# A two-layer graph network on 8 cores: shared sum banks, wider chain steps, fewer whole pieces and reordered opening loads

### What is the reference?

```python
# x: 4096 x 128, adj: 4096 x 4096 (weighted, sparse, diagonal set), all f32
h = relu(layernorm(x))
agg = adj @ h
msg = relu(agg @ W_msg.T + b_msg)
gi, gh = msg @ W_ih.T + b_ih, h @ W_hh.T + b_hh
r, z = sigmoid(gi_r + gh_r), sigmoid(gi_z + gh_z)
n = tanh(gi_n + r * gh_n)
x = x + (1 - z) * n + z * h
h = relu(layernorm(x))
norm = ||h||  (per node)
cos = beta * (h @ h.T) / (norm @ norm.T + 1e-7)
P = softmax(cos + (1 - adj) * -1e9, axis=1)
x = x + P @ h
```

### Which lines change?

Whole are now chunk 0, the first six pieces of chunk 1 and the last two of all. The first four loads of the own chunk go to the mask ring, where they serve as pieces first and as masks later, and are interleaved with four node groups instead of three; the ring takes the loads after them. The maxima are taken in another order; the low and high halves of the first activations, and x + h0, go by chunk and are made among the pieces of chunk 1 and later. The GRU's message, hn and in products are written to the bank that held the chunk's sums, not to the banks GB and GA. `STEP` is wider, with tables of its own for the first chunk and the last but one. ScalarE evaluates one Exp at the start.

```diff
-WHOLE = 2
+WHOLE, FIRST_WHOLE = 2, 6
 VALS, HALF_BANK = D + 4, 256
-GROUPS = ((0, 4), (4, 12), (12, 32))
+GROUPS = ((0, 4), (4, 12), (12, 20), (20, 32))
+MAX_ORDER = (1, 8, 9, 10, 11, 2, 12, 13, 14, 15, 3, 4, 5, 6, 7)
+HALVES_ORDER = (3, 4, 5, 6, 7, 0, 1, 2)
+LOW_HALVES_AT = {18: 3, 20: 4, 22: 5, 24: 6, 25: 7, 26: 0, 27: 1, 28: 2}
...
+FIRST_STEP = {
+    "h turned": -3, "hT": -2, "sums taken": 0, "msg product": 2, "msgT": 3, "r, z and hn products": 4,
+    "r, z and hn": 5, "reset part": 5, "in product": 7, "candidate's argument": 8, "candidate": 9, "kept part": 10,
+    "gru turned": 12, "residual": 13, "centred": 14, "norms": 14, "invert": 15, "h1": 17, "keys turned": 19,
+    "keys high": 20, "keys low": 20, "norms kept": 15,
+}
 STEP = {
...
+    "h turned": -3, "hT": -2, "sums taken": 0, "msg product": 2, "msgT": 3, "r, z and hn products": 4,
+    "r, z and hn": 5, "reset part": 5, "in product": 6, "candidate's argument": 7, "candidate": 8, "kept part": 9,
+    "gru turned": 10, "residual": 11, "centred": 12, "norms": 12, "invert": 13, "h1": 15, "keys turned": 16,
+    "keys high": 17, "keys low": 17, "norms kept": 13,
+}
...
+    "h turned": -3, "hT": -2, "sums taken": -1, "msg product": 1, "msgT": 1, "r, z and hn products": 2,
+    "r, z and hn": 3, "reset part": 3, "in product": 4, "candidate's argument": 5, "candidate": 6, "kept part": 7,
+    "gru turned": 8, "residual": 8, "centred": 9, "norms": 9, "invert": 10, "h1": 11, "keys turned": 13,
+    "keys high": 13, "keys low": 13, "norms kept": 10,
 }
...
-ADD, EXP, WEIGH, MASK_LEAD = 1, 2, 6, 5
...
+    mx = sb("own_max_in_two", [P, H, CH])
+    m_bc = mx[:, 1, :]
...
@@ -127,9 +149,8 @@
     nT = sb("nT", [P, CH])
     dT = sb("dT", [P, CH])
 
...
@@ -171,6 +193,7 @@
...
         load, half = n * H // Q, n % (Q // H)
-        return ring[:, load % RING, H * half:H * (half + 1), :]
+        home = mring if load < MRING else ring
+        return home[:, (load - MRING) % RING, H * half:H * (half + 1), :]
...
-            if i >= RING:
...
                         if n < NPC:
-                            sp.wait_ge(s_mx, max(n, 1))
+                            sp.wait_ge(s_mx, MAX_ORDER.index(n) + 1)
...
+        for m in range(len(GROUPS)):
+            load_nodes(m)
+            load_mask(m)
+        for i in range(MRING, MRING + RING):
+            load(i)
+        for s in range(Q // H * RING, LAST + 1):
...
-            if i == Q // H * RING - 1:
+            if s == Q // H * RING + 3:
                 sp.dma_start(wT[:, :, :], w_in).then_inc(s_w, 16)
-            for g in range(NCH):
+            for g in range(MRING, NCH):
...
+        act.wait_ge(s_id, 2)
+        nc.scalar.activation(warm[:, :], ident[:, 0:1], ACT.Exp).then_inc(s_warm, 1)
...
+        def h0_high(g):
+            act.wait_ge(s_h0, R * (g + 1))
...
-            nc.scalar.activation(msgT[:, :], GB, ACT.Relu, bias=bias[:, 0:1]).then_inc(s_msg, 1)
+            nc.scalar.activation(msgT[:, :], CHAIN[g % 2], ACT.Relu, bias=bias[:, 0:1]).then_inc(s_msg, 1)
...
+        def h0_low(g):
+            dve.wait_ge(s_h0hi, HALVES_ORDER.index(g) + 1)
+            nc.vector.scalar_tensor_tensor(out=h0_lo[:, nodes(g), :], in0=h0[:, nodes(g), :], scalar=1.0 / A_SCALE,
...
+        def x_plus_h0(g):
+            dve.wait_ge(s_h0, R * (g + 1))
...
+            if g < MRING:
+                dve.wait_ge(s_agg, Q // H * (g + 1))
...
-        for n in range(1, NPC):
+        for n in MAX_ORDER:
             own_max(n)
-            if n == 4:
-                x_plus_h0(0)
-                x_plus_h0(1)
-            if n == 8:
-                x_plus_h0(2)
-            if n == 12:
-                for m in range(len(GROUPS)):
-                    h0_low(m)
         max_over_tiles()
         for s in range(NPC - AHEAD, LAST + 1):
             n = s + AHEAD
+            if s in LOW_HALVES_AT:
+                h0_low(LOW_HALVES_AT[s])
...
                 low(n)
+            if s in AT["sums taken"]:
+                x_plus_h0(AT["sums taken"][s])
...
         def aggregate(n):
             c, k = n // NPC, n % NPC
             slot = splits(n) % SPLIT
-            if c == 1 and k == 0:
-                pe.wait_ge(s_h0lo, len(GROUPS))
+            if c == 1 and k % (R // H) == 0:
+                pe.wait_ge(s_h0lo, HALVES_ORDER.index(k * H // R) + 1)
+            if c == 2 and k == 0:
+                pe.wait_ge(s_h0lo, NCH)
             if k == 0 and c >= 2:
-                pe.wait_ge(s_aggT, c - 1)
+                pe.wait_ge(s_t, c - 1)
...
-                pe.wait_ge(s_t, g)
+                pe.wait_ge(s_z, g)
...
-            if g:
-                pe.wait_ge(s_kl, g)
-            else:
+            if g == 0:
                 pe.wait_ge(s_w, 16)
-            product(GB, 0, aggT[:, :]).then_inc(s_msgps, 1)
+            product(CHAIN[g % 2], 0, aggT[:, :]).then_inc(s_msgps, 1)
...
-            pe.wait_ge(s_t, NCH)
+            pe.wait_ge(s_kl, NCH - 1)
...
         def candidate(g):
-            pe.wait_ge(s_z, g + 1)
-            product(GA, 3, msgT[:, :]).then_inc(s_nps, 1)
+            pe.wait_ge(s_qn, g + 1)
...
-            pe.wait_ge(s_qn, g + 1)
+            if g:
+                pe.wait_ge(s_kl, g)
```

More of the change, by code:

```diff
@@ L30 @@
 NORM_INV_MAX = 0.7071
-STEP = {
[L33 to L36, removed]
+FIRST_STEP = {
[4 more added lines that the diff above has]
+}
+STEP = {
+    "h turned": -3, "hT": -2, "sums taken": 0, "msg product": 2, "msgT": 3, "r, z and hn products": 4,
[3 more added lines that the diff above has]
+}
+LAST_BUT_ONE_STEP = {
+    "h turned": -3, "hT": -2, "sums taken": -1, "msg product": 1, "msgT": 1, "r, z and hn products": 2,
+    "r, z and hn": 3, "reset part": 3, "in product": 4, "candidate's argument": 5, "candidate": 6, "kept part": 7,
+    "gru turned": 8, "residual": 8, "centred": 9, "norms": 9, "invert": 10, "h1": 11, "keys turned": 13,
+    "keys high": 13, "keys low": 13, "norms kept": 10,
 }
@@ L44 @@
 SPACING = 3
-ADD, EXP, WEIGH, MASK_LEAD = 1, 2, 6, 5
+ADD, EXP, WEIGH, MASK_LEAD = 1, 2, 6, 3
 TAIL = NT - 2 * R
@@ L50, with steps @@
 TAIL_WEIGH = (2, 3, 4, 7, 10, 11, 12, 13)
+def steps(g):
+    return FIRST_STEP if g == 0 else LAST_BUT_ONE_STEP if g == NCH - 2 else STEP
 def tile_slots():
@@ L56, in tile_slots @@
     for t in range(TAIL):
-        s = max(s + SPACING, NPC * (t // R + 1) + STEP["keys turned"] + LAG)
+        s = max(s + SPACING, NPC * (t // R + 1) + steps(t // R)["keys turned"] + LAG)
         slots.append(s)
@@ L88, in build_program @@
     m_col = sb("own_max", [P, R])
-    m_bc = sb("own_max_broadcast", [P, CH])
+    mx = sb("own_max_in_two", [P, H, CH])
+    m_bc = mx[:, 1, :]
     xs = sb("xs", [P, NT, D])
@@ L109, in build_program @@
     ident = sb("ident", [P, P])
+    warm = sb("warm", [P, 1])
     stats = sb("stats", [P, NT, 6])
@@ L128, in build_program @@
     dT = sb("dT", [P, CH])
-    mx = hT
     x1_own = sb("x1_own", [P, R, D])
-    x1_rest = sb("x1_rest", [P, R, D])
+    x1_rest = mx[:, 0, :].rearrange("p (r d) -> p r d", r=R)
     mean_neg = sb("mean_neg", [P, R])
@@ L158, in build_program @@
     LOG = ps[:, 5, :]
+    CHAIN = AGG
     OUT = [ps[:, 6 + r // 2, HALF_BANK * (r % 2):HALF_BANK * (r % 2) + D + 1] for r in range(R)]
@@ L173, in build_program @@
     s_h0lo = sem("h0_lo_ready")
+    s_warm = sem("table_loaded")
     s_y = sem("x_plus_h0_ready")
@@ L241, in build_program @@
     MASK_SLOT = [SLOT[R * g] - MASK_LEAD for g in range(NCH - 1)] + [NPIECE]
-    AT = {step: {NPC * (g + 1) + STEP[step]: g for g in range(NCH - 1)} for step in STEP}
+    AT = {step: {NPC * (g + 1) + steps(g)[step]: g for g in range(NCH - 1)} for step in STEP}
     LAST_AT = {NPIECE + slot: [step for step in LAST_STEP if LAST_STEP[step] == slot] for slot in LAST_STEP.values()}
@@ L267, in whole @@
     def whole(n):
-        return n < NPC or n % NPC >= NPC - WHOLE
+        return n < NPC + FIRST_WHOLE or n >= NPIECE - WHOLE
     def splits(n):
@@ L282, in piece @@
         load, half = n * H // Q, n % (Q // H)
-        return ring[:, load % RING, H * half:H * (half + 1), :]
+        home = mring if load < MRING else ring
+        return home[:, (load - MRING) % RING, H * half:H * (half + 1), :]
     def wait_piece(engine, n):
         load = n * H // Q
-        engine.wait_ge(s_ring[load % RING], 16 * (load // RING + 1))
+        if load < MRING:
+            engine.wait_ge(s_mring[load], 16)
+        else:
+            engine.wait_ge(s_ring[(load - MRING) % RING], 16 * ((load - MRING) // RING + 1))
     def masks(g):
@@ L303, in _, with load_nodes, load_mask @@
     def _(sp):
+        def load_nodes(m):
+            t0, t1 = GROUPS[m]
+            sp.dma_start(xs[:, t0:t1, :], x_in[:, t0:t1, :]).then_inc(s_x[m], 16)
+        def load_mask(g):
+            if g >= MRING:
+                sp.wait_ge(s_add, R * (g - MRING + 1))
+            sp.dma_start(masks(g), adj_in[OWN, g, :, :, :]).then_inc(s_mring[g % MRING], 16)
         def load(i):
-            if i >= RING:
```

(57 more changed lines are left out.)

### Where does the old version spend its time?

The page is one execution under the profiler, slowest core; times in us unless marked ns, Lnnn a source line. Parts: engine busy times, 40 slices in busy tenths (PEclk is TensorE's granted clock), DMA queues, the critical chain, the costliest instruction groups (busy, mean ns, idle before and its releaser), DMA issues.

```text
span 348.4 us, 5075 instructions; the slowest of 8 cores (340.1 to 348.4 us)
## 1 busy us (share of the span) xinstructions
PE 301.8 (87%) x1277; PEld 156.3 (45%) x1277; DVE 266.8 (77%) x553; ACT 207.2 (59%) x364; POOL 0.8 (0%) x7
## 2 busy tenths in 40 slices
PE   0089976989899979997999999998999999998591
PEld 0034432444344545464545644564456545654461
DVE  3789999786788669876978698778887889756652
ACT  0439234654777468836786588567857686625540
POOL 0000000000000000000000000000000000000000
PEclk9999996999899999999999999999999999999878
DMA  5997979998099938995499849983998399300000
GB/s 114 295 351 233 277 229 275 314 333 281 22 309 295 340 130 219 314 338 214 156 297 315 314 127 291 318 332 87 293 338 324 101 338 343 139 0 0 4 0 34
DMA packets 11407, 78.68 MB, mean 226 GB/s; under 512 B 1520, under 2 KB 1520, under 8 KB 2032
## 3 DMA queue, kind: packets, MB, share of 16 engines
q1 hardware_dynamic: 11088, 78.32, 69.6%
q10 hardware_dynamic: 288, 0.00, 0.0%
HBM read 78.06 MB, written 0.26 MB: 225 GB/s over the span
## 4 chain that ended last, share of the span: by engine, by line
PE 34%; DVE 24%; DMA 17%; issue 11%; ACT 10%; DVEq 1%; ACTq 0%; SPq 0%
DMA adj_ring<-adj_t 16%; PE ps L874 6%; PE ps L868 5%; PE ps L870 5%; PE ps L869 5%; PE ps L854 4%; DVE hT L613 4%; PE ps L988 4%; DVE split_lo L600 4%; ACT z L432 3%; ACT sq L442 2%; ACT h_then_values_and_ones L457 2%; PE ps L841 2%; DVE stats L564 2%; DVE stats L667 2%
## 5 line engine op out<-in xcount | busy, mean ns | idle before, releaser
L600 DVE SCALAR_TENSOR_TENSOR split_lo<-adj_ring,split_hi 128x1024 f16<-128x1024 f32 x98 | 117.3, 1221 | 27.9 <-ACT split_hi L375 21.5
L375 ACT ACTIVATE split_hi<-adj_ring 128x1024 f16<-128x1024 f32 x98 | 100.4, 1049 | 39.7 <-DMA adj_ring<-adj_t 37.6
L868 PE MATMUL ps<-split_hi,h_hi 128*128 128x512 f16 x196 | 75.1, 383 | 5.5 <-DVE split_lo L600 5.4
L854 PE MATMUL ps<-adj_ring,h_then_values_and_ones 128*128 128x512 f32 x120 | 58.9, 635 | 19.0 <-ACT h_then_values_and_ones L364 19.0
L869 PE MATMUL ps<-split_lo,h_hi 128*128 128x512 f16 x196 | 75.0, 383 | 0.0
L870 PE MATMUL ps<-split_hi,h_lo 128*128 128x512 f16 x196 | 75.0, 382 | 0.0
L854 PEld LDWEIGHTS ps<-adj_ring,h_then_values_and_ones 128*128 128x128 f32 x120 | 23.1, 202 | 43.0 <-issue 43.0
L988 PEld LDWEIGHTS ps<-h_then_values_and_ones,p 128*128 128x128 f32 x256 | 34.0, 196 | 7.5 <-issue 4.7
L988 PE MATMUL ps<-h_then_values_and_ones,p 128*128 128x129 f32 x256 | 34.2, 280 | 0.1
L868 PEld LDWEIGHTS ps<-split_hi,h_hi 128*128 128x128 f16 x196 | 19.4, 99 | 28.5 <-issue 11.7
L870 PEld LDWEIGHTS ps<-split_hi,h_lo 128*128 128x128 f16 x196 | 19.3, 99 | 23.7 <-issue 1.0
(11 more groups left out here) (103 smaller groups left out, 272.2 us busy)
## 6 DMA issues: line engine op xcount, KB each, us to landing
adj_ring<-adj_t SPq DMA_DIRECT2D x64, 1024.0 KB, 9.5
mask_ring<-adj_t SPq DMA_DIRECT2D x8, 1024.0 KB, 12.0
xs<-x_nodes SPq DMA_DIRECT2D x1, 1280.0 KB, 13.1
xs<-x_nodes SPq DMA_DIRECT2D x1, 512.0 KB, 8.2
wT<-weights_t SPq DMA_DIRECT2D x1, 448.0 KB, 19.5
xs<-x_nodes SPq DMA_DIRECT2D x1, 256.0 KB, 3.8
out_nodes<-x_rest SPq DMA_DIRECT2D x1, 256.0 KB, 2.0
bias<-biases ACTq DMA_DIRECT2D x1, 3.5 KB, 4.0
```

Of the source, the lines that this page charges most:

```text
L375: nc.scalar.activation(split_hi[:, splits(n) % SPLIT, :, :], piece(n), ACT.Copy, scale=A_SCALE).then_inc(s_hi, 1)
L600: nc.vector.scalar_tensor_tensor(out=split_lo[:, slot, :, :], in0=piece(n), scalar=A_SCALE, in1=split_hi[:, slot, :, :], op0=ALU.mult, op1 ...
L854: last = nc.tensor.matmul(AGG[c % 2], lhsT=h0[:, j, :], rhs=piece(n)[:, q, :], start=j == 0, stop=j == NT - 1)
L868: nc.tensor.matmul(AGG[c % 2], lhsT=h0_hi[:, j, :], rhs=hi, start=j == 0, stop=False)
```

### What were the times without the change?

| what | value |
|---|---|
| time, median of 3 (lowest to highest) | 348.38 us (347.1 to 350.1) |
| profiled execution: its own time / span shown | 350.04 us / 348.4 us (core 5; the cores span 340.1 to 348.4) |
| TensorE, VectorE, ScalarE busy | 301.8, 266.8, 207.2 us |
| TensorE busy of 40 us: 120-160, 160-200, 200-240, 240-280 | 37.85, 38.08, 38.56, 39.59 us |
| VectorE busy of 40 us, same windows | 31.42, 31.43, 32.35, 33.63 us |
| TensorE busy at 320-330 us | 5.21 us |
| TensorE's waits other than the two of the opening, by releaser | 6.5 + 2.7 + 1.8 + 1.8 + 1.3 + 0.5 + 0.3 = 14.9 us |
| split piece: ScalarE high half (L375), VectorE low half (L600) | 1049 ns, 1221 ns |
| f32 products in a dense stretch (L854, 30.27, 30.70, 31.13 us) | weight loads 0.43 us apart, two a product |
| adjacency load (1 MB) to landing, median | 9.5 us |
| moved by DMA | 78.68 MB, mean 226 GB/s |

### What was predicted before the run?

The prediction took TensorE to bound the kernel. Gains of 6 + 5.4 + 2.5 + 2.6 + 3 = 19.5 us, less 3 us, gave 348.4 - 16.5, about 332 us, range 323 to 342.

### Did it help?

Slower: a run takes 9.7% more time than it did.

The changed kernel took 381.69 us (380.86 to 382.35, 4 runs) where the kernel before took 347.74 us on the same chip: a ratio of 1.0968 (95% interval 1.0900 to 1.1036), slower. The cores span 370.4 to 380.2 us.

The account below looks back on a forecast made before the run.

Parts of the forecast that it names:

- the wider steps, and products that no longer wait for the keys' bank, recover about 3 us: After the opening: wider steps and products not waiting for the keys' bank recover about 3 of TensorE's 15 us of waits.
- whole pieces which become split give 2.6 us: Thirty whole pieces become 24, each saving TensorE 0.43 us, 2.6 us in all; VectorE and ScalarE have room for the splits.
- The way to a slower time that was named: Splits and moved halves fill VectorE, five middle chunks each wait 3 us for keys, the end lengthens: 353 us; slower, chance 0.04.
- the first sums end 6 us earlier: In the opening: loads sent in order of use start aggregation at about 12 to 13 us, not 19.0, gaining 6 us.
- the 5.4 us wait and 2.5 us of lowered clock go: Six whole pieces in chunk 1 cover the 5.4 us wait for the first split piece; about 2.5 us of lowered clock goes.
- 3 us had been taken off: Estimated 3 us loss: VectorE starts the maxima some 4 us later and may hold piece 22 up.
- TensorE bounds the kernel before: From 120 to 280 us TensorE is busy 37.9 to 39.6 us of every 40, so it bounds the kernel.

### Why was the prediction wrong?

The forecast was 332 us (323 to 342) and faster; the kernel took 381.69 us against 347.74. **The main cause is the new order of work: the wider step tables and the splitting of each chunk's last two pieces.** With the old tables, the mask step at its old distance and the last pieces whole, but the banks and the opening changed, the kernel took 344.42 us. In the traces the loss is TensorE waiting: on ScalarE and VectorE splits, which TensorE needs only four pieces later, now stood ahead of the norms, values and key halves that it needs next (22.2 us of waits for values, 6.5 before). Each part put back into that kernel:

| kernel with banks and opening changed | time, us | ratio to the kernel before |
|---|---|---|
| old tables, last pieces whole | 344.42 | 0.9965 |
| old tables, last pieces split | 360.61 | 1.0426 |
| wide tables, last pieces whole | 368.47 | 1.0696 |
| wide tables, last pieces split (the change) | 381.69 | 1.0968 |

"Tables" includes the distance of the mask step, which went back with them and was not tried alone. The tables cost 24.1 us or 7.3 points of the ratio, the pieces 16.2 us or 4.6 points; both together cost 10.0 points where the parts add up to 11.9. The rows were timed on three chips, each beside the kernel before, so the ratios carry the comparison.

- **That the wider steps, and products that no longer wait for the keys' bank, recover about 3 us.** This is the step that failed, by size and sign: the wide tables cost 24.1 us. The wider steps were taken for slack. What counts is where an entry stands between the splits of its engine. VectorE at step s has first to finish the low half for piece s + 4. So key halves made at step 17 and used at step 18 bind TensorE to a VectorE that has passed the split for piece 21; before, they stood at step 12 and were used at 16. The wait for them was 11.5 us with the wide tables and whole pieces, and nothing with all tables old. Moving these entries three steps earlier, and the values one, brought back 6 us (362.45 against 368.47). The other half of the step had nothing to recover: of the 14.9 us that TensorE waited after the opening in the kernel before, no part is a product waiting for the keys' bank. The largest part, 6.5 us, is transposes waiting for a chunk's values.
- **That whole pieces which become split give 2.6 us, on engines that are busy at most 84%.** The price on TensorE was right: f16 passes start 0.215 us apart, f32 passes 0.43. The use of the busy share was wrong. With the old tables, splitting the last two pieces of chunks 1 to 6 gave VectorE 13.9 us and ScalarE 10.7 us of work and should have saved TensorE 12 x 0.43 = 5.2 us (an estimate); the kernel took 16.2 us longer. VectorE was still busy 77% of the span. The whole pieces had left a hole without splits on the steps where the norms are made and inverted. With the hole closed the inversion began 5.3 us after the centring, not 2.8, and TensorE waited 13.9 us for values, not 0.6.
- **The way to a slower time that was named: VectorE fills up, each of five middle chunks waits 3 us more for its keys, and the end grows longer, 353 us; slower by any means had a chance of 4%.** That the middle chunks would wait was right, the reason was not: VectorE was busy 29.0 to 30.7 us of every 40 from 120 to 320 us, less than before (31.4 to 33.6), TensorE waited more for values than for keys, and the time from the last sums to the last keys hardly changed (15.5 to 15.6 us). It was also too small: one middle chunk went from 36.4 to 41.7 us. The sum from the traces: 35.2 us for a chunk in which TensorE never stops, less 0.9 for two pieces split, plus 4.45 for values, 1.0 for key halves and 1.7 at half clock, is 41.5. The last term was not in the forecast at all.
- **That the first sums end 6 us earlier.** They ended 4.8 us earlier at the median of the cores, but only 2.0 us earlier on the slowest core of each kernel. There TensorE began at 10.1 us, not 19.0, but its first eight f32 passes ran 0.86 us apart, it waited 3.8 us for the second node group, and the passes behind that wait ran 0.86 us apart again. Passes 0.43 us apart came at 26.5 us, against 25.5 in the kernel before.
- **That the 5.4 us wait and 2.5 us of lowered clock go.** The wait for the first split piece went, and no wait for a later one came, for which 3 us had been taken off. In chunk 1 others came, 4.7 us for the GRU output among them, and the chunk took 44.0 us against 43.2. Banks and opening together, with the six whole pieces of chunk 1, are worth 0.35% (0.9965, 0.9931 to 0.9999). In that kernel chunk 1 lost 3.9 us at the median of the cores (47.1 against 43.2), of which the six pieces that are whole instead of split account for an estimated 6 x 0.43 = 2.6 us. Chunks 2 to 6 gained 0.6 us each at the median of the cores and 1.3 us each on the slowest ones, where TensorE's wait for values fell from 6.5 to 0.6 us over the span; which part of the change did that is open. Neither the banks nor the opening were tried alone.
- **That TensorE bounds the kernel before** stands: with the old order it was busy 37.9 us of 40, and 40.00 of 40 with the banks and the opening changed. That TensorE was busy 95 to 99% of the middle stages did not mean that the order on the other engines had room to change.

Not settled: how the rest of the tables' 24 us divides between the place of residual, inversion and values on ScalarE and VectorE, the later steps of TensorE itself, the joints between unlike tables and the mask step. No run moved one of these alone.

### What carries over to other kernels?

In a kernel whose engines run a fixed order, price a reordering by what stands ahead of each entry on its own engine, and by how many pieces ahead of the consumer that engine has to be, not by the distance to the producer and not by busy shares. Look for holes in the bulk work that a short chain uses, before filling them. And test an order whole: restored in the middle chunks alone it took 372.7 us (last pieces whole) and 385.0 us (split), and restored everywhere 344.4 and 360.6.

### What did the runs show of the hardware?

- ScalarE and VectorE took their instructions in program order in the timelines shown: a norm chain of 0.16 us instructions waited behind 1.23 us splits. The Trainium skill, "PSUM — Partial Sum Buffer", section "Engine vs sequencer instructions", calls these queues "strict FIFO"; the traces agree.
- The granted clock fell to 0.50 after one wait of 4.45 us. In the run with the wide middle table it also fell to 0.50 after a wait of 2.40 us that followed one of 1.50 us by 5 us of work; these rows are its windows:

```profile
180.00:182.00 2.00, 0.35 (x1) 0.00 (x0) 2.00 (x4) 1.81 (x3) 0.00 (x0) 1.00 0.76 164
182.00:184.00 2.00, 1.25 (x6) 0.61 (x7) 2.00 (x3) 0.55 (x1) 0.00 (x0) 0.99 0.94 356
184.00:186.00 2.00, 2.00 (x6) 0.76 (x5) 2.00 (x3) 0.48 (x1) 0.00 (x0) 0.50 1.12 328
186.00:188.00 2.00, 2.00 (x7) 0.84 (x5) 1.11 (x2) 1.28 (x2) 0.00 (x0) 0.65 0.79 270
```

  With the key halves and values made earlier, where the middle chunks waited 0.6 to 1.6 us at a time, it stayed at 1.00.
- On the slowest core of the changed kernel the early start bought little rate: eight f32 passes 0.86 us apart from 10.1 us on, a wait of 3.8 us, and again 0.86 us until 26.5 us, at a granted clock of 0.50 from 20 to 25 us. On a core with the same opening where that wait was 1.76 us (both middle table and whole pieces old), the eight passes ahead of it were 0.86 us apart too, and those behind it 0.43 from the start.
- The rows do not show the slow passes of the very first stretch: the granted clock reads 1.00 from 10 to 15 us in the changed kernel and from 20 to 25 us in the kernel before, while the passes start 0.86 us apart.
